# Cosine groups first, dot product groups last, and an even spread of the row maxima in a transformer layer's attention

**Profile.** The page is one execution under the profiler, slowest core; times in us unless marked ns, Lnnn a source line. Parts: engine busy times, 40 slices in busy tenths (PEclk is TensorE's granted clock), DMA queues, the critical chain, the costliest instruction groups (busy, mean ns, idle before and its releaser), DMA issues. The chain is left out here.

```text
span 6064.1 us, 86979 instructions
## 1 busy us (share of the span) xinstructions
PE 4773.6 (79%) x27802; PEld 2087.8 (34%) x27802; DVE 2827.8 (47%) x6582; ACT 2623.9 (43%) x3639; POOL 132.8 (2%) x140
## 2 busy tenths in 40 slices
PE   2878778598878788698878778788878787788585
PEld 1233242344233232444232332434232332334353
DVE  2645646443645546343636446443636455443212
ACT  1635546224636456323636455423546355423010
POOL 2000000000000000000000000000000000000311
PEclk9979888769879888869889898869888798869798
DMA  5020211221120202130220202040220202041342
GB/s 160 17 77 2 77 42 36 77 90 48 31 77 2 77 19 60 54 113 22 57 77 2 77 14 64 14 153 15 64 64 14 77 2 77 14 153 43 92 103 73
DMA packets 213785, 353.42 MB, mean 58 GB/s; under 512 B 31864, under 2 KB 182884, under 8 KB 211633
## 3 DMA queue, kind: packets, MB, share of 16 engines
q1 hardware_dynamic: 185376, 280.48, 15.3%
q10 hardware_dynamic: 21776, 57.81, 3.1%
q0 software_dynamic: 6144, 9.02, 0.7%
HBM read 201.42 MB, written 148.98 MB: 58 GB/s over the span
## 5 line engine op out<-in xcount | busy, mean ns | idle before, releaser
L578 ACT ACTIVATE E<-PS 128x768 f32<-128x768 f32 x2592 | 1962.9, 811 | 1537.1 <-PE PS L531 952.6
L755 DVE TENSOR_REDUCE MX<-PS 128x1 f32<-128x384 f32 x2304 | 1187.3, 554 | 619.2 <-PE PS L622 582.0
L560 PE MATMUL PS<-E,VP 128*32 128x384 f32 x10368 | 1231.2, 547 | 9.2 <-ACT E L578 8.7
L622 PE MATMUL PS<-AK,AQ 64*128 64x384 f16 x2880 | 923.5, 377 | 377.2 <-DVE MX L755 172.9
L622 PEld LDWEIGHTS PS<-AK,AQ 64*128 64x128 f16 x2880 | 265.4, 98 | 838.7 <-DVE MX L755 471.0
L531 PE MATMUL PS<-CR,CL 64*128 64x384 f16 x2304 | 454.7, 389 | 88.9 <-DMA CR<-scratch_PDI 42.7
L531 PE MATMUL PS<-AQ,AK 64*128 64x384 f16 x2880 | 486.4, 335 | 41.9 <-ACT E L578 30.5
L752 DVE TENSOR_REDUCE FKP<-PS 128x3 f32<-128x384 f32 x576 | 311.1, 556 | 372.5 <-PE PS L630 298.8
L424 PE MATMUL PS<-XT,Wqkcv 96*96 96x384 f32 x768 | 316.9, 572 | 132.9 <-ACT XT L406 101.0
L582 DVE COPY PARTS<-PS 128x384 f32<-128x384 f32 x216 | 120.1, 556 | 558.8 <-PE PS L560 558.8
L531 PEld LDWEIGHTS PS<-AQ,AK 64*128 64x128 f16 x2880 | 140.7, 93 | 606.9 <-ACT E L578 500.6
(11 more groups left out here) (223 smaller groups left out, 4257.2 us busy)
## 6 DMA issues: line engine op xcount, KB each, us to landing
scratch_PDI<-PARTS SPq DMA_DIRECT2D x208, 288.0 KB, 4.1
scratch_XD<-E SPq DMA_DIRECT2D x48, 638.0 KB, 4.6
DW<-scratch_XD SPq DMA_DIRECT2D x36, 576.0 KB, 5.7
AK<-scratch_PDI SPq DMA_DIRECT2D x80, 192.0 KB, 3.8
AQ<-scratch_PDI SPq DMA_DIRECT2D x80, 192.0 KB, 3.8
scratch_XD<-PARTS SPq DMA_DIRECT2D x24, 638.0 KB, 4.0
CL<-scratch_PDI SPq DMA_DIRECT2D x64, 192.0 KB, 3.4
CR<-scratch_PDI SPq DMA_DIRECT2D x64, 192.0 KB, 3.8
```

The lines of the kernel that those rows point to most:

```text
L560: last = v.eng.matmul(PS[32 * j:32 * j + 32, 4 + half, 0:HALF], VP[:, kt, g * G + j, :], halves(exp_tile(4 * n + 2 * half + j // 2))[:, j ...
L578: v.inc(v.eng.activation(halves(exp_tile(unit)), src, ACT.Exp, bias=bias, scale=scale), "e_act")
L622: last = v.eng.matmul(out, AQ[rows(par), pair, qt * P:(qt + 1) * P], AK[rows(par), pair, half * HALF:(half + 1) * HALF], start=True, stop= ...
L755: v.inc(v.eng.tensor_reduce(MX[:, half, h * NT + qt:h * NT + qt + 1], src, AX.X, ALU.max), "m_free")
```

**Starting point.**

| what | value |
| --- | --- |
| time, median of 3 | 6060.15 us |
| profiled execution: its own time, its span | 6065.97 us, 6064.1 us |
| mean granted TensorE clock | 0.848 |
| busy, share of span: TensorE, VectorE, ScalarE | 79%, 47%, 43% |
| row maxima of the layers (L755), 2304 of them | 1187.3 us busy, 554 ns each |
| exponentials (L578), 2592 of them | 1962.9 us busy, 811 ns each |
| TensorE waiting in L622 for VectorE's L755, whole span | 172.9 us, 495 times |
| TensorE waiting for the transposed maxima's load (`AQ<-scratch_MD`) | not among the listed waits |
| first layer, 143 to 174 us | granted clock 0.50, 17 exponentials |
| first layer, 192 to 292 us | granted clock 1.00 |

**Computes.**

```python
for i in range(L):                       # L = 4, for each of B = 4 batches
    q, k, v, c = heads(...)              # 12 heads of 16
    denom = cn * jnp.swapaxes(cn, -1, -2)
    s1 = 1.0 - jnp.einsum('bhld,bhrd->bhlr', c, c) / denom + eye
    p1 = jax.nn.softmax(s1, axis=-1)     # "cosine": bounded, needs no row maximum
    s2 = jnp.einsum('bhld,bhrd->bhlr', q, k) * scale
    p2 = jax.nn.softmax(s2, axis=-1)     # "dot product": needs each row's maximum first
    p = BETA * p1 + (1.0 - BETA) * p2
    ctx = jnp.einsum('bhlr,bhrd->bhld', p, v)
    ...
```

**Modification.** In the layers, the third cosine run comes before the first dot product run, and the rate is 5.8 maxima in every block from the third on. The last of the 144 maxima then falls in block 26. The tail attention is as before.

```diff
-LAYER_ORDER = list(attention_order([(COS, 0), (COS, 1), (DOT, 0), (COS, 2), (DOT, 1), (DOT, 2)], 0,
-                                   lambda n: 0 if n < 2 else 6.5 if n < 10 else 5.3, 1))
+LAYER_ORDER = list(attention_order([(COS, 0), (COS, 1), (COS, 2), (DOT, 0), (DOT, 1), (DOT, 2)], 0,
+                                   lambda n: 0 if n < 2 else 5.8, 1))
```

**Estimate beforehand.** TensorE was to bound the layer's attention while maxima run, ScalarE afterwards. Per layer, +6.8, -1.5, -0.6 and -1.4 gave +3.3 us, over 16 layers +53: 6060 becomes 6113 us, stated as 6110, range 6065 to 6140.

**Effect.** Slower: a run takes 1.9% more time than it did.

The changed kernel takes 6179.2 us (median of 4 runs, 6164.04 to 6190.27) beside 6063.6 us for the kernel before in the same comparison: a ratio of 1.0191, 95% interval 1.0163 to 1.0219. It is slower by about 116 us, more than twice the forecast 50.

What follows compares the result with a forecast made beforehand.

Steps and rivals of the forecast that it cites:

- the forecast 50: Whole kernel: the predicted slowdown, from 6060 us to a stated 6110 us; slower had a chance of 0.68.
- the order of the runs brings nothing: First dot product run in the layers: no listed TensorE wait is for transposed maxima, so reordering only allows the other rate.
- the terms at full clock: Per layer: 35 half blocks from rate 5.3 to 5.8, +6.8 us; 7 from 6.5, -1.5; maxima ending earlier, -0.6.
- estimated split of the half blocks: Per layer at full clock: some 35 half blocks go from rate 5.3 to 5.8, about 7 from 6.5 to 5.8.
- the gain where the rate was 6.5: About 7 half blocks a layer at full clock, from 2.33 us each to 2.12: -1.5 us.
- 1.4 us a layer of gain for its lighter load: Half clock stretch: about nine half blocks have 3.1 maxima fewer, at an estimated 0.45 us each.
- the strongest way to the other side: Slow clock stretch: VectorE's waits vanish, full clock comes with more blocks done; 5 us a layer back, time near 6030 us.

**Why the prediction was right in direction and wrong in size.**

**The direction, right.** The prediction said that the order of the runs brings nothing and that the rate costs time. With the order changed and the old rates kept the kernel took 6056.4 us, a ratio of 0.9983 (0.9963 to 1.0003) to the kernel before. The whole loss is the rate's.

**The main cause, right but undersized.** At full clock a half block (two exponentials, one product with the values and the maxima between them) takes 1.40 us with two maxima when it stands between heavier ones, 2.20 with three and 2.66 with four. The second maximum hides, the third waits for one of the two PSUM banks that VectorE still reads. The even rate of 5.8 turns most twos into threes: a layer has 6 half blocks of two and 44 of three, where it had 13 of two, 34 of three and 4 of four. The prediction put the terms at full clock at 6.8 - 1.5 - 0.6 = +4.7 us a layer. Measured, the half blocks from 15 on (of 72, counted from 0) went from 111.6 to 117.9 us, +6.3 us. Over 16 layers that is 101 us, the main part of the loss. Of the missing 1.6 us, about 0.9 is the prediction's estimated split of the half blocks. Counted one by one with the prices above, and 1.54 us where there is no maximum, they give 104.7 us before and 110.3 after, +5.6: the gain where the rate was 6.5 is 0.9 us for five half blocks, not 1.5 for seven, and the rest costs 6.5, not 6.2. The other 0.7 us is a wait that was not in the sum: the last maximum now falls so close to the transposition of its group that TensorE waits 13.5 us in 16 layers for the negated values, and that half block takes 2.42 us where it took 1.68.

The price by the half block was also tested by itself. With the old rate early and the even one late the kernel took 6142.0 us, +82, and the half blocks from 15 on 117.3 us. With exactly these maxima clumped into fours and twos they took 116.0 us, 20 us less in 16 layers for the same work. The whole kernel took 6102.0 us, 40 us less, but the other half of that gain lies in the part where the two are the same.

**The slow stretch, wrong.** This is the step that failed. The prediction took the stretch at half clock as fixed in length and booked 1.4 us a layer of gain for its lighter load. As the strongest way to the other side it named a larger gain there, of 5 us a layer, because VectorE's waits would vanish. The gain is there, 49.5 to 47.7 us for the first 15 half blocks. But the waits did not vanish, as a half block with three maxima still has one of 0.33 us, and the stretch is not fixed. In four of 16 layers TensorE stayed at 1.2 GHz for 71.7 us instead of about 34, and each of these layers took another 11.1 us, 44 us in all. The clock did the opposite of the named risk. With the even rate only in blocks 2 to 9 the kernel took 6115.8 us, +56, and five layers had a stretch of 61.4 us; 23.2 us of new waits for the load of the last group's maxima are also in that time.

**What ends the slow stretch.** All nine long stretches in those two kernels (the changed one, and that with the even rate in blocks 2 to 9 only) ended at the first half block with two maxima, thus without the wait of 0.33 us, behind the first two normalisations: half block 24 with 5.8 throughout, 21 with 5.3 from block 10. With two light half blocks put at 16 and 17, the three layers that missed the first chance rose in 16, after 44.4 us. The Trainium skill says on the page "TensorE: Matmul & The Clock Gate", section "What's actually happening", that "the default state is throttled, and activity releases the throttle". The traces agree only in part. In these layers the rise came where TensorE had no idle. But TensorE stayed at 1.2 GHz while it was 0.91 busy (26.36 of 29 us), and in each of these twelve layers it had run 10.8 us without any idle in half blocks 13 to 15 before, and the clock did not rise.

**What stays open.** Why the even rate misses the rise at the first normalisations more often is not settled. In the profiled executions 12 of 48 layers with the rate of 5.8 in blocks 2 to 9 missed it in half blocks 13 and 14, 6 of 64 with the old 6.5 there and 0 of 16 with 6.0. Part of the difference in the long stretches is what stands around these half blocks. With 6.5, five of the six that missed it rose in half block 15, and only one went on to 21. In 14 more of these 64 layers the clock had come back early, in half block 8 or 12, each right behind one with four maxima, which at half clock takes 3.80 us instead of 3.34 with the same single wait. With 5.8 no rise came between half blocks 6 and 12. That the fours bring this is not shown, as no run changed them alone.

**What to carry to other kernels.**

Side work that is dealt out between the steps of a pipeline has a price by the group, not by the piece: measure what a step takes with two, three and four pieces, and choose the mix of groups, since an even spread can be the dearest one. In this kernel a light step that left TensorE without any wait was also a chance for its clock to rise, though not a sure one, so an even rhythm with the same small wait in each step can be worse than an uneven one. After every shift of such a rate, look at where the last piece lands: one that ends right ahead of its consumer exposes the whole chain between them.

**What the runs showed of the hardware.**

In the changed kernel TensorE's granted clock fell to 0.50 some 10 us after the first exponential of a layer, in or right behind a wait for operands (4.28 us in the first layer), and came back in the 12 ordinary layers 42 to 46 us after that exponential, with TensorE about nine tenths busy between. Which layers missed the rise goes with a small shift in time, a pattern found afterwards in these traces and not tested by a run of its own. Measured from the fall to the first exponential of half block 5, the twelve layers with the rate of 5.8 in blocks 2 to 9 that missed it had 4.62 to 5.03 us; the other layers with this rate that had such a fall all lie outside that span, the nearest at 4.60 and 5.07 us. With a rate of 6.0 throughout, two layers had 4.91 and 5.00 us and did get the rise, in half block 14. The runs show that this goes together, and not why.

Taking away the long stretches did not pay by itself: with two light half blocks no first stretch was over 44.4 us, and the kernel still took 6168.9 us. In the profiled execution the 44 us of the long stretches came back nearly whole from other places: about 12 us of longer waits for the negated maxima (25.6 us in place of 13.5, 1.60 us a layer), 12 us in the layers where the clock fell again for 3.4 or 6.8 us behind that wait, 10 us in the layer with the further stretch of 27.3 us, and 5 us in the three layers with 44.4 us.
